# Another order of the tiles of local attention, layer norm and projections in a transformer block on one core

## The chip, the core and the metric

The kernel runs on one core of one Trainium2 chip. The metric is the device time of one execution in microseconds (us), lower is better; a kernel's time is the median of its runs.

## The reference, cut to what matters

The input is x, 32 batch entries of 512 tokens with 256 features, float32. Each entry passes through three stages: attention with 16 heads of 16 and low-rank additions to its weights, a residual and a layer norm; then a "light" branch, attention with 8 heads of 64 in windows of 64 tokens, each window looking at itself and its two neighbours; and a "heavy" branch on the 128 and 256 tokens that a router selects. The sum is normalized again.

```python
def first(x):                       # 16 heads of 16
    Q, K, V = (lora_linear(x, W, b, A, B) for W, b, A, B in qkv)
    attn = softmax(einsum('nqhd,nkhd->nhqk', Q, K) / sqrt(16))
    return lora_linear(einsum('nhqk,nkhd->nqhd', attn, V), Wo, bo, Ao, Bo)

x = layernorm(x + first(x))
light = local_attn(ln(x) * ln_w + ln_b, Wqkv, Wout_l)   # 8 heads of 64, windows of 64
iq, ikv = route(x, rt_q, 128), route(x, rt_kv, 256)     # 50 iterations and a top-k each
heavy = heavy_attn(x[iq], x[ikv], ...)
out = layernorm(x + light + where_selected(heavy, null_q))
```

## The kernel before

The kernel has three stages in a row: the repetitions with attention, first layer norm and light branch for all 32 entries (about 4400 us of the span), the routing, and the heavy branch. The change lies in the first.

`run(phases)` writes out a software pipeline. In one repetition four pieces of four different entries run interleaved: "load" projects queries and keys of one entry, "next" takes the row maxima of another's scores and its values, "cur" computes the softmax and its product with the values of a third, "prev" does everything behind that for a fourth: transposes to tokens, output projection, residual, layer norm, router scores, and the light branch. Thirty repetitions have the pieces next, cur and prev together; one more has cur and prev, the last prev only. Six repetitions stand in the body of a hardware loop.

A repetition has 64 steps, written (m, k) in the code, with step number 4m + k. Every engine walks the same 64 steps in program order and takes its share of each; they meet by semaphores. At every even step TensorE computes two sets of scores of the first attention: L891 ("cur"), which ScalarE exponentiates into probs (L549), and L904 ("next"), of which VectorE takes the negated row maximum (L646). L891 of an even step needs the probs of the last even step done, L904 the maximum of the last one, since each has one pair of PSUM banks. At the steps with k = 1 TensorE multiplies probs by values (L753). All else is "tiles", which `tiles_of(m, k, has)` hands out to the steps. A tile is a piece of TensorE work into one of three rotating PSUM banks, then one instruction or more of ScalarE or VectorE (`TAKEN_BY`) that takes it out. A tile's matmuls wait until the tile three places earlier in the order has been taken.

The tiles, with their TensorE lines:

- "tok" 0 to 3 (L769): attention output transposed to tokens, taken by VectorE with the division by the sum. "aT" 0, 1 (L773), and "y" 0, 1 (L778): output projection; VectorE adds the residual x_s (L682).
- "qk" 0 to 3 (L784): query and key projections, taken by ScalarE; GpSimd splits each in two parts (L489, L492), which SP writes to memory (`write_parts`). "v" 0, 1 (L789): values, taken by VectorE (L685).
- After y, VectorE takes the statistics (L718, L721), GpSimd computes the scales, VectorE writes the normalized x1 (L727) and does the router's eight dot products with sums (L734), called the routing reduce here. ScalarE scales x1 to xn (L606). "rt" (L794) transposes the reduce's sums; "xl" 0, 1 (L798) transpose xn, ScalarE and VectorE (L713) make the high and low parts xlT of it.
- "lp" 0 to 11 (L205 to L207): projections of the light branch.
- "S" 0 to 15: scores of the local heads, four for each pair of heads. "S early" (S 4p, S 4p+1) is the first half of a pair p, "S late" (S 4p+2, S 4p+3) the second. S late begins with L825. VectorE takes maxima (L657; L654 and L655), ScalarE exponentiates (L565) and sums up; VectorE's reciprocal (L707) stands at its own step, then GpSimd scales the probabilities of the two heads (L523, L526).
- "T" 0 to 15: transposes of those (the first half of a head begins with L846, the second with L849), taken by ScalarE when even (L597), by VectorE when odd (L697). "O" 0 to 3 (L866): the product with the values, "lz" 0, 1 (L874): the light output projection.
- "mx" (L764): transposed maxima, at steps 17, 33, 49 and 63.

SP issues all DMAs of a repetition in one fixed order, each behind its waits; GpSimd's work too is one queue: residual bias (L498), scales, four splits, then the local probabilities.

Steps 0 to 25 are called the head here, the four pairs begin at steps 26, 34, 42 and 50, and the tail is steps 58 to 63.

## Time and profile before

| | us |
|---|---|
| median of 3 runs | 5510.98 |
| lowest, highest | 5499.09, 5515.56 |
| the profiled execution | 5505.42 |
| its span, first to last instruction | 5503.7 |
| TensorE busy in the span | 4608.4 (84%) |
| VectorE busy | 3076.4 (56%) |
| ScalarE busy | 2572.9 (47%) |
| GpSimd busy | 1270.3 (23%) |

The granted clock of TensorE is 0.915 of full speed over the span. The rows are read like this: PE is TensorE's matmuls, PEld its weight loads, DVE is VectorE, ACT ScalarE, POOL GpSimd, SP the queue of the DMAs. In a timeline a row has start, length, engine, line, operation, output <- inputs, and in brackets how long the engine was idle before and which instruction released it. "f32 x4" at the end means four instructions in one row. A window's row has, per engine, the busy time in it and the count of instructions, then the granted clock, where 1.00 is 2.4 GHz and 0.50 is 1.2 GHz.

### The profile page before, as it was taken

The page shows a single profiled execution, that of the slowest core. Times are in us where ns is not written, and L with a number is a line of the kernel's source. Part 1 is how long each engine was busy: PE and PEld are TensorE (multiplying, and loading weights), DVE is VectorE, ACT ScalarE, POOL GpSimd, SP SyncE. Part 2 cuts the span into 40 slices and gives each one's busy share as a digit, 9 for nine tenths or more (in the row PEclk, how much of TensorE's full clock was granted, in tenths as well). Part 3 has the DMA queues.
Part 4 walks back from the last instruction along what each step waited for, and adds up shares of the span by engine and source line. Part 5 has one row for each costly group of instructions (what it writes and reads, how often), then busy time and mean ns, then how long its engine had stood idle before and what let it go on. Part 6 is the DMA issues. An engine that isn't in the chain of part 4 may idle for free. (4 is left out here: it accounts for less than half of the span.)

```text
span 5503.7 us, 77469 instructions
## 1 busy us (share of the span) xinstructions
PE 4608.4 (84%) x26936; PEld 2765.7 (50%) x26936; DVE 3076.4 (56%) x6178; ACT 2572.9 (47%) x5404; POOL 1270.3 (23%) x1361
## 2 busy tenths in 40 slices
PE   3888998888888988889888889898888606998898
PEld 1344444444444444444444444444444405877787
DVE  4555555555555555555565555555553355656666
ACT  0445555545555544555455555455555332433343
POOL 1122222222222222222122222222211102433333
PEclk7799999999999999999999999999999757999998
DMA  3211112111111111211121111112100001222121
GB/s 110 68 55 62 55 55 61 60 55 55 60 55 55 55 55 55 63 60 55 55 62 59 61 60 55 55 55 62 55 24 13 17 0 60 68 68 68 62 72 56
DMA packets 192687, 307.65 MB, mean 56 GB/s; under 512 B 40416, under 2 KB 80288, under 8 KB 192288
## 3 DMA queue, kind: packets, MB, share of 16 engines
q1 hardware_dynamic: 192288, 302.48, 17.5%
q8 instruction: 233, 3.82, 0.3%
q14 instruction: 166, 1.36, 0.1%
HBM read 182.52 MB, written 117.70 MB: 55 GB/s over the span
## 5 line engine op out<-in xcount | busy, mean ns | idle before, releaser
L646 DVE TENSOR_REDUCE nmax<-PS 128x2 f32<-128x1024 f32 x1024 | 1251.9, 1223 | 643.2 <-PE PS L904 628.4
L549 ACT ACTIVATE probs<-PS 128x1024 f32<-128x1024 f32 x1024 | 1049.3, 1025 | 703.1 <-PE PS L891 700.8
L891 PE MATMUL PS<-qs,ks 50*128 50x512 f32 x2048 | 561.0, 531 | 71.7 <-issue 32.5
L523 POOL TENSOR_TENSOR pl_two<-pl_two,recl 128x768 f32<-128x768 f32 x192 | 281.6, 1467 | 1356.6 <-DVE recl L707 1356.6
L753 PE MATMUL PS<-probs,vx 128*17 128x512 f32 x4096 | 586.9, 647 | 0.0
L904 PE MATMUL PS<-ks,qs 48*128 48x512 f32 x2048 | 467.4, 441 | 72.8 <-DVE nmax L646 55.4
L565 ACT ACTIVATE pl_two<-PS,nml 128x256 f32<-128x256 f32 (+1 forms) x768 | 333.7, 445 | 203.0 <-DVE nml L657 123.8
L891 PEld LDWEIGHTS PS<-qs,ks 50*128 50x128 f32 x2048 | 216.0, 202 | 382.5 <-issue 323.3
L697 DVE COPY qk<-PS 128x448 f32<-128x448 f32 x256 | 159.9, 625 | 309.4 <-PE PS L855 309.4
L498 POOL TENSOR_TENSOR xn<-xn,b_o 128x1024 f32<-128x1024 f32 x32 | 75.3, 2354 | 1011.7 <-DMA xn<-in_x_dram 1011.7
L866 PE MATMUL PS<-qk,vl 128*64 128x256 f32 (+1 forms) x2048 | 263.1, 406 | 40.4 <-DVE qk L697 19.4
L904 PEld LDWEIGHTS PS<-ks,qs 48*128 48x128 f32 x2048 | 226.5, 206 | 124.4 <-DVE nmax L646 95.8
L1249 ACT ACTIVATE ph<-PS,nmh 128x257 f32<-128x257 f32 x256 | 118.3, 475 | 316.7 <-DVE nmh L1280 316.7
L205 PE MATMUL PS<-xlT,wl 128*128 128x512 f32 x512 | 228.8, 447 | 38.9 <-DVE xlT L713 38.9
L874 PE MATMUL PS<-wlo,qkl 128*128 128x256 f32 x1024 | 228.6, 382 | 24.9 <-ACT qkl L599 24.9
L866 PEld LDWEIGHTS PS<-qk,vl 128*64 128x64 f32 x2048 | 173.3, 155 | 138.4 <-issue 48.5
L834 PE MATMUL PS<-qkl 64*128 64x256 f32 x1536 | 242.4, 421 | 0.0
L874 PEld LDWEIGHTS PS<-wlo,qkl 128*128 128x128 f32 x1024 | 192.3, 190 | 59.5 <-ACT qkl L599 35.1
L654 DVE TENSOR_REDUCE nml<-PS 128x1 f32<-128x256 f32 x256 | 107.5, 420 | 203.0 <-PE PS L834 203.0
L825 PE MATMUL PS<-qkl 64*64 64x128 f32 x1024 | 58.4, 295 | 193.2 <-ACT pl_two L565 140.3
L207 PE MATMUL PS<-xlT,wl 128*128 128x512 f32 x512 | 209.2, 409 | 0.0
L206 PE MATMUL PS<-xlT,wl 128*128 128x512 f32 x512 | 208.2, 407 | 0.0
(243 smaller groups left out, 9361.7 us busy)
## 6 DMA issues: line engine op xcount, KB each, us to landing
parts_d<-parts SPq DMA_DIRECT2D x256, 256.0 KB, 2.1
qs<-parts_d SPq DMA_DIRECT2D x768, 64.0 KB, 2.2
ks<-parts_d SPq DMA_DIRECT2D x768, 64.0 KB, 2.2
xT_s<-in_xT_dram SPq DMA_DIRECT2D x32, 512.0 KB, 4.0
xn<-in_x_dram SPq DMA_DIRECT2D x32, 512.0 KB, 3.9
norm_d<-xn SPq DMA_DIRECT2D x32, 512.0 KB, 2.6
light_d<-x SPq DMA_DIRECT2D x32, 512.0 KB, 3.0
norm<-norm_d SPq DMA_DIRECT2D x32, 512.0 KB, 4.6
```

Of the source, the lines that this page charges most:

```text
L205: nc.tensor.matmul(out_, a(LO), b(HI), start=start, stop=False)
L207: return nc.tensor.matmul(out_, a(HI), b(HI), start=False, stop=stop)
L523: nc.gpsimd.tensor_tensor(wide, wide, recl[:, h, 0:3].rearrange("p (j a) -> p j a", a=1) .broadcast_to([P, 3, 2 * P]), ALU.mult).then_inc( ...
L549: nc.scalar.activation(probs[:, 2 * (n % 4):2 * (n % 4) + 2, :], PS[:, 2:4, :], ACT.Exp).then_inc(s_p, 1)
L565: ins = nc.scalar.activation(to[:, 2 * P * j:2 * P * j + wide], b[:, 2 * P * (j % 2):2 * P * (j % 2) + wide], ACT.Exp, bias=nml[:, h, j:j ...
L646: nc.vector.reduce_max(top[:, u // 2 % 4, u % 2, :], PS[:, 0:2, :], AX.X, negate=True).then_inc(s_max, 1)
L753: ins = nc.tensor.matmul(PS[32 * r:32 * r + W1, PV_BANK, :], vx[par][:, t, 4 * hg + r, :], probs[:, (4 * m + r) % 8, :], start=t == 0, sto ...
L834: ins = nc.tensor.matmul(into[r][:, at_], q[r][:, j * P - WIN:j * P + WIN], k[r][:, (j - 1) * P:(j + 1) * P], start=False, stop=True, skip ...
L866: ins = nc.tensor.matmul(b[D2 * r:D2 * r + D2, first:last], vl[:, kb, D2 * (2 * n + r):D2 * (2 * n + r + 1)], pTl[:, 2 * r + kb // 2, from ...
L874: ins = nc.tensor.matmul(b[:, E * (t % 2):E * (t % 2) + E], alT[:, m, t * P:(t + 1) * P], wlo[:, m, :], start=m == 0, stop=m == M2 - 1)
L891: ins = nc.tensor.matmul(PS[:, 2 + a, :], ks[par][rows, slot, t * P:(t + 1) * P], qs[par][rows, slot, :], start=True, stop=True)
L904: ins = nc.tensor.matmul(PS[:, a, :], qs[1 - par][rows, slot, t * P:(t + 1) * P], ks[1 - par][rows, slot, :], start=True, stop=True)
```

## The change

`tiles_of` gets other places for nearly all tiles of "prev", and for those of "load" and "next":

- S late of each pair moves from its third to its fifth step (two steps back), the reciprocal from the fifth to the seventh, O by one step. T 4p moves from the seventh to the eighth step of the pair, T 4p+1 from the eighth to the first of the next pair, ahead of the next S early there. lp 10 and 11 move by one step each.
- tok, aT, y and the qk move ahead: y from step 8 to 6, the statistics from 8 to 6, x1 from 10 to 8, the routing reduce from 11 to 9, ScalarE's xn from 12 to 10, xl from 14, 15 to 12, 13, the lp from 17 to 24 now at 15 to 22.
- v 0 moves from step 11 to 9, v 1 from 12 to 14; rt from 13 to 16.
- SP's write of the router scores moves behind the four writes of the parts.

No instruction is added or removed. The new file's lines are three lower than the old one's from L421 on.

```diff
         p, step = divmod(at_ - 26, 8)
         if p >= 0:
             if p < 4 and step == 0:
+                if p:
+                    names.append(f"T {4 * p - 3}")
                 names += [f"S {4 * p}", f"S {4 * p + 1}"]
-            if p < 4 and step == 2:
+            if p < 4 and step == 4:
                 names += [f"S {4 * p + 2}", f"S {4 * p + 3}"]
...
-            if p < 4 and step in (6, 7):
-                names.append(f"T {4 * p + step - 6}")
+            if p < 4 and step == 7:
+                names.append(f"T {4 * p}")
...
-        for n, place in enumerate(((2, 3), (3, 0))):
+        for n, place in enumerate(((2, 1), (3, 2))):
             if (m, k) == place:
                 names.append(f"v {n}")
...
-                            if "prev" in has:
-                                sp.wait_ge(*taken(f, "rt"))
-                                sp.dma_start(seq(route_d, p - 1).rearrange("a r s -> (a r) s"), rsT).then_inc(s_route_out, 16)
                             if "load" in has:
                                 write_parts(1)
...
                                 write_parts(2)
                                 write_parts(3)
+                            if "prev" in has:
+                                sp.wait_ge(*taken(f, "rt"))
+                                sp.dma_start(seq(route_d, p - 1).rearrange("a r s -> (a r) s"), rsT).then_inc(s_route_out, 16)
...
-                                    if "prev" in has and 4 * m + k in (30, 38, 46, 54):
+                                    if "prev" in has and 4 * m + k in (32, 40, 48, 56):
...
-                                    if "prev" in has and (m, k) == (2, 3):
+                                    if "prev" in has and (m, k) == (2, 1):
```

VectorE in the head, from the addition of the residual to the second split of xlT. x is x1 or y, the ISA rows are the routing reduce. Before:

```order
L682 TENSOR_TENSOR x<-PS,xn 128x512 x2
L718 BN_STATS stats<-x 128x6 x4
L721 BN_AGGR mv<-stats 128x2 x4
L646 TENSOR_REDUCE nmax<-PS 128x2
L727 TENSOR_SCALAR x<-x,mv,sc 128x256 x4
L685 TENSOR_TENSOR vx<-PS,b_v 128x32x16
L734 ISA qkl,rs<-x,rt 128x256
...
L646 TENSOR_REDUCE nmax<-PS 128x2
L685 TENSOR_TENSOR vx<-PS,b_v 128x32x16
L646 TENSOR_REDUCE nmax<-PS 128x2
L713 TENSOR_TENSOR xlT<-oT,xlT 128x512
```

And now:

```order
L679 TENSOR_TENSOR x<-PS,xn 128x512 x2
L715 BN_STATS stats<-x 128x6 x4
L718 BN_AGGR mv<-stats 128x2 x4
L643 TENSOR_REDUCE nmax<-PS 128x2
L724 TENSOR_SCALAR x<-x,mv,sc 128x256 x4
L682 TENSOR_TENSOR vx<-PS,b_v 128x32x16
L731 ISA qkl,rs<-x,rt 128x256
...
L643 TENSOR_REDUCE nmax<-PS 128x2 x2
L710 TENSOR_TENSOR xlT<-oT,xlT 128x512
```

The rows ahead of the reduce read alike, but they stand two steps earlier: the first maximum behind the reduce is step 12's before and step 10's now. The second copy of values has gone from behind it.

TensorE at the same place, from the first value projection on. L891 (now L888) and L904 (now L901) are one even step's two scores. Before:

```order
L789 MATMUL PS<-w_v,xT_s 128x256 x4
L891 MATMUL PS<-qs,ks 128x512 x2
L904 MATMUL PS<-ks,qs 128x512 x2
L789 MATMUL PS<-w_v,xT_s 128x256 x4
L753 MATMUL PS<-probs,vx 17x512 x4
L794 MATMUL PS<-ident,rs 8x128
L891 MATMUL PS<-qs,ks 128x512 x2
L904 MATMUL PS<-ks,qs 128x512 x2
L798 MATMUL PS<-ident,xn 128x128 x8
```

And now:

```order
L786 MATMUL PS<-w_v,xT_s 128x256 x4
L888 MATMUL PS<-qs,ks 128x512 x2
L901 MATMUL PS<-ks,qs 128x512 x2
L888 MATMUL PS<-qs,ks 128x512 x2
L901 MATMUL PS<-ks,qs 128x512 x2
L795 MATMUL PS<-ident,xn 128x128 x4
L750 MATMUL PS<-probs,vx 17x512 x4
L795 MATMUL PS<-ident,xn 128x128 x4
```

The second value projection has gone from between two even steps, whose scores now follow each other.

TensorE at the start of the second pair: the second half of T (rows with L849 first), S early (L829, L834), the first half of the next T (L846 first). Before, from the values' matmuls of the first pair's last step:

```order
L753 MATMUL PS<-probs,vx 17x512 x4
L849 MATMUL PS<-ident,pl_two 128x128
L852 MATMUL PS<-ident,pl_two 128x128
L849 MATMUL PS<-ident,pl_two 128x128
L855 MATMUL PS<-ident,pl_two 128x64
L764 MATMUL PS<-ident,nmax 16x128
L891 MATMUL PS<-qs,ks 128x512 x2
L904 MATMUL PS<-ks,qs 128x512 x2
L829 MATMUL PS<-far,halves 128x512 x2
L834 MATMUL PS<-qkl 128x256 x4
```

And now, from just behind T 0:

```order
L761 MATMUL PS<-ident,nmax 16x128
L888 MATMUL PS<-qs,ks 128x512 x2
L901 MATMUL PS<-ks,qs 128x512 x2
L846 MATMUL PS<-ident,pl_two 128x128
L849 MATMUL PS<-ident,pl_two 128x128
L846 MATMUL PS<-ident,pl_two 128x128
L852 MATMUL PS<-ident,pl_two 128x64
L826 MATMUL PS<-far,halves 128x512 x2
L831 MATMUL PS<-qkl 128x256 x4
```

The second half of T stands behind the pair's first scores and ahead of S early.

## Rows read from the trace of the kernel before

**Rows 1.** The page: busy time of each engine, share of the span, instructions.

```profile
PE 4608.4 (84%) x26936; PEld 2765.7 (50%) x26936; DVE 3076.4 (56%) x6178; ACT 2572.9 (47%) x5404; POOL 1270.3 (23%) x1361
```

**Rows 2.** Windows: column names, one repetition, then its head and its pairs.

```profile
core 0: us, PE busy (x) PEld busy (x) DVE busy (x) ACT busy (x) POOL busy (x), PEclk, DMA share, GB/s
2072.90:2202.20 129.30, 114.92 (x675) 62.06 (x671) 74.44 (x127) 67.47 (x137) 28.61 (x33) 0.96 0.19 58
2072.90:2125.00 52.10, 48.32 (x236) 26.58 (x232) 32.92 (x62) 26.06 (x38) 14.18 (x17) 0.97 0.29 97
2125.00:2186.40 61.40, 52.27 (x359) 26.02 (x356) 35.09 (x56) 37.31 (x94) 14.43 (x16) 0.94 0.15 40
```

**Rows 3.** Groups by line, TensorE, 600 to 3900 us: busy, mean | idle before.

```profile
L825 PE MATMUL PS<-qkl 64*64 64x128 f32 x808 | 45.4, 291 | 151.0 <-ACT pl_two L565 110.1 <-ACT xn L565 40.9
```

**Rows 4.** Waits over the whole span: total us, times, longest.

```profile
POOL xn L498 <- DMA xn<-in_x_dram: 1011.7, 32, 60.1
...
DVE x L682 <- POOL xn L498: 73.2, 21, 6.2
```

**Rows 5.** Timeline of the head: start, length, engine, line, operation [idle before].

```profile
2086.45 2.35 POOL L498 TENSOR_TENSOR xn<-xn,b_o 128x1024 f32<-128x1024 f32 x1 [29.82 <-DMA xn<-in_x_dram]
...
2088.90 1.29 DVE L682 TENSOR_TENSOR x<-PS,xn 128x512 f32<-128x512 f32 x2 [2.68 <-POOL xn L498]
```

**Rows 6.** Timeline of the head, second part.

```profile
2096.46 0.42 DVE L734 CUSTOM_DVE_ANT_0 qkl<-x,rt 128x256 f32<-128x256 f32 x1
...
2097.35 0.69 POOL L489 CAST parts<-qk 128x512 fp32r<-128x512 f32 x1 [0.24 <-POOL sc L201]
...
2098.25 1.53 DVE L734 CUSTOM_DVE_ANT_0 qkl<-x,rt 128x256 f32<-128x256 f32 x1
...
2098.34 1.05 PE L753 MATMUL PS<-probs,vx 128*17 128x512 f32 x8
...
2100.74 1.21 DVE L646 TENSOR_REDUCE nmax<-PS 128x2 f32<-128x1024 f32 x1
...
2100.97 0.27 PE L794 MATMUL PS<-ident,rs 128*8 128x128 f32 x1 [1.57 <-DVE rs L734]
...
2108.04 0.47 PE L205 MATMUL PS<-xlT,wl 128*128 128x512 f32 x1 [1.33 <-DVE xlT L713]
```

**Rows 7.** Timeline of one pair (the third), first part.

```profile
2026.94 0.55 PE L891 MATMUL PS<-qs,ks 50*128 50x512 f32 x2
...
2027.79 1.22 DVE L646 TENSOR_REDUCE nmax<-PS 128x2 f32<-128x1024 f32 x1
...
2029.13 1.29 DVE L657 TENSOR_REDUCE nml<-PS 128x2 f32<-128x512 f32 x2
...
2031.94 0.45 PE L825 MATMUL PS<-qkl 64*64 64x128 f32 x8 [1.64 <-ACT xn L565]
2032.10 1.04 ACT L549 ACTIVATE probs<-PS 128x1024 f32<-128x1024 f32 x1
...
2033.16 1.05 PE L753 MATMUL PS<-probs,vx 128*17 128x512 f32 x8
```

**Rows 8.** Timeline of the same pair, second part, and the next two pairs' starts.

```profile
2035.47 1.22 DVE L646 TENSOR_REDUCE nmax<-PS 128x2 f32<-128x1024 f32 x1
...
2035.70 1.74 PE L866 MATMUL PS<-qk,vl 128*64 128x192 f32 x16 [0.29 <-ACT xn L565]
...
2036.60 0.19 DVE L707 RECIPROCAL recl<-suml 128x8 f32<-128x8 f32 x1
...
2037.37 0.50 PE L891 MATMUL PS<-qs,ks 50*128 50x512 f32 x2
...
2038.84 0.24 PE L846 MATMUL PS<-ident,pl_two 64*128 64x64 f32 x1 [0.74 <-POOL pl_two L526]
...
2039.49 1.05 PE L753 MATMUL PS<-probs,vx 128*17 128x512 f32 x8
...
2041.36 0.50 PE L891 MATMUL PS<-qs,ks 50*128 50x512 f32 x2
...
2057.11 0.56 PE L891 MATMUL PS<-qs,ks 50*128 50x512 f32 x2
```

More of the change, by code:

```diff
@@ L62, in tiles_of @@
     names = []
+    at_ = 4 * m + k
     if "prev" in has:
-        if m == 0:
-            names.append(f"tok {k}")
-        if m == 1 and k in (1, 2):
-            names.append(f"aT {k - 1}")
-        if (m, k) == (2, 0):
-            names += ["y 0", "y 1"]
-        if (m, k) == (3, 1):
-            names.append("rt")
-        if m == 3 and k >= 2:
-            names.append(f"xl {k - 2}")
-        if (4, 1) <= (m, k) <= (6, 0):
-            names.append(f"lp {LP_ORDER[4 * (m - 4) + k - 1]}")
-        p, step = divmod(4 * m + k - 26, 8)
+        names += {0: ["tok 0", "tok 1"], 1: ["tok 2"], 2: ["tok 3"], 4: ["aT 0", "aT 1"], 6: ["y 0", "y 1"],
+                  12: ["xl 0"], 13: ["xl 1"], 16: ["rt"]}.get(at_, [])
+        if 15 <= at_ < 23:
+            names.append(f"lp {LP_ORDER[at_ - 15]}")
+        p, step = divmod(at_ - 26, 8)
         if p >= 0:
             if p < 4 and step == 0:
+                if p:
+                    names.append(f"T {4 * p - 3}")
                 names += [f"S {4 * p}", f"S {4 * p + 1}"]
-            if p < 4 and step == 2:
+            if p < 4 and step == 4:
                 names += [f"S {4 * p + 2}", f"S {4 * p + 3}"]
-            if p == 0 and step in (1, 3, 4, 5):
-                names.append(f"lp {(8, 9, 10, 11)[(1, 3, 4, 5).index(step)]}")
-            if p < 4 and step in (6, 7):
-                names.append(f"T {4 * p + step - 6}")
+            if p == 0 and step in (1, 3, 5, 6):
+                names.append(f"lp {(8, 9, 10, 11)[(1, 3, 5, 6).index(step)]}")
+            if p < 4 and step == 7:
+                names.append(f"T {4 * p}")
+            if p == 4 and step == 0:
+                names.append("T 13")
             if p and step in (1, 3):
                 names.append(f"T {4 * p - 2 + step // 2}")
-            if p and step == 4:
+            if p and step == 5:
                 names.append(f"O {p - 1}")
@@ L92, in tiles_of @@
     if "load" in has:
-        for n, place in enumerate(((1, 0), (1, 3), (2, 1), (2, 2))):
+        for n, place in enumerate(((0, 3), (1, 1), (1, 3), (2, 0))):
             if (m, k) == place:
@@ L600, in _ @@
                                         ins.then_inc(c_act, 1)
-                                    if "prev" in has and (m, k) == (3, 0):
+                                    if "prev" in has and (m, k) == (2, 2):
                                         act.wait_ge(s_x1, T * (prevs + 1))
@@ L702, in _ @@
                                         ins.then_inc(c_dve, 1)
-                                    if "prev" in has and 4 * m + k in (30, 38, 46, 54):
-                                        n = (4 * m + k - 30) // 8
+                                    if "prev" in has and 4 * m + k in (32, 40, 48, 56):
+                                        n = (4 * m + k - 32) // 8
                                         dve.wait_ge(*taken(f, f"S {4 * n + 3}"))
@@ L708, in _ @@
                                                              suml[:, 2 * n:2 * n + 2, :].rearrange("p h j -> p (h j)")).then_inc(s_lrec, 1)
-                                    if "prev" in has and (m, k) in ((3, 3), (4, 0)):
-                                        n = m - 3
+                                    if "prev" in has and (m, k) in ((3, 1), (3, 2)):
+                                        n = k - 1
                                         dve.wait_ge(s_xhi, 2 * prevs + n + 1)
@@ L714, in _ @@
                                                                 ALU.subtract).then_inc(s_xlo, 1)
-                                    if "prev" in has and (m, k) == (2, 0):
+                                    if "prev" in has and (m, k) == (1, 2):
                                         dve.wait_ge(*taken(f, "y 1"))
@@ L722, in _ @@
                                         ins.then_inc(s_var, 1)
-                                    if "prev" in has and (m, k) == (2, 2):
+                                    if "prev" in has and (m, k) == (2, 0):
                                         dve.wait_ge(s_rstd, prevs + 1)
```

## The prediction

> **What bounds the kernel now.** I read the page first: TensorE is busy for 84% of the span and no other engine for more than 56% [rows 1]. Its 16% of idle time and its time at the low clock level are what an order of tiles can change. The windows say where that lies. One repetition (one batch entry) takes 129.3 us: the head (steps 0 to 25) 52.1 us with 48.3 busy, the four pairs of local heads (from step 26) 61.4 us with 52.3 busy, the tail 15.8 us [rows 2]. So the pairs hold 9 of the 14 idle us. Their granted clock is 0.94; since the clock has two levels, 1.2 and 2.4 GHz, 0.06 x 2 x 61.4 = 7.4 us of them ran at the low level. I read them as two stretches of 3.7 us, each of which costs a pair some 1.3 us (15.75 us with one against 14.42 without [rows 8]). The head's 0.97 gives 3.1 us, one stretch more.
>
> The idle time of the pairs is mostly one wait. The second half of the local scores (S late, L825) waits until ScalarE has exponentiated the first half, because it needs those PSUM banks: 151.0 us in the groups by line [rows 3], over 25 repetitions, 6.0 us each, and 1.64 us in the pair shown [rows 7]. In the head, VectorE ends last. The layer norm cannot begin before the residual is there: GpSimd waits for the input's DMA every time (32 of 32), and VectorE's y waits for GpSimd in 21 of 32 [rows 4].
>
> **The wait that goes.** With S late two steps on, its banks are free long before. That takes 6.0 us of waiting per repetition away. If nothing took its place the pairs would be at 55.4 us or, without their two slow stretches, lower. So I follow the pair's chain of dependences in its new order, from the durations of one pair [rows 7, 8], and ask what is late next. Zero is the start of the first scores at 2026.94.
>
> First half: the row maximum of the attention starts at 0.85 and takes 1.22. The transpose T 4p-3 now stands ahead of S early; a half of T takes 0.65 (2038.84 to 2039.49). S early's maximum, which began at 2.19, begins at 2.84. From it to the start of the next probs there are 2.97 us of ScalarE (2029.13 to 2032.10: four exponentials, then the copy of T), so probs start at 5.81 and end at 6.85. TensorE now has nothing between T 4p-1 and the next scores, which must wait for those probs: it arrives at about 5.9, so a **new wait of 1.0 us**.
>
> Second half: the scores start at 6.85, their maximum at 7.70, the maxima of S late at 8.92. TensorE goes on through scores (0.7), S late (1.22, 2031.94 to 2033.16) and O (1.67, 2035.70 to 2037.37) and begins the next scores at 10.44. Their maximum begins about 0.8 later, 11.2, and the reciprocal stands behind it on VectorE, 1.13 after it starts (2035.47 to 2036.60): 12.35. From the reciprocal to T 4p GpSimd takes 2.24 (2036.60 to 2038.84): 14.6. TensorE, with only scores and the values matmuls (1.0) left after O, is there at 12.1: a **new wait of 2.5 us** on L846 (L843 in the new file), where the pair shown had 0.74. The pair ends 0.65 later, at 15.25, 0.2 more where a maximum is transposed. The pair shown took 2041.36 - 2026.94 = 14.42 with its 0.2 and without a slow stretch. Applied to the old order, the same chain gives 14.4, so I trust it to 0.3 us.
>
> The first pair has value projections of the local attention instead of T and O; there the reciprocal moves behind such a copy too, and T 0 waits about 2.1 us: 15.45. Sum of the four at full clock: 15.45 + 15.25 + 15.45 + 15.25 = 61.4 us, as much as before with its slow stretches. Bounds of the unknown part, which is how often the clock falls: never gives 61.4; after each of four waits, at 1.2 us lost for each (the next pair, with a fall, took 2057.11 - 2041.36 = 15.75 against 14.42 [rows 8], and I take part of the 1.33 as absorbed by the later waits), 66.2. Before, two of three waits of 1.6 to 1.9 us were followed by a fall. The new ones are four of 2.1 to 2.5 us; at the same share 2.7 falls, 3.2 us. I take that: pairs 64.6, **+3.2 us**.
>
> [...]
>
> **The head.** y moves up two steps. That gains nothing: VectorE's add starts at 2088.90 and waited for GpSimd, not for TensorE: it begins when GpSimd's bias addition (2086.45 + 2.35) is done [rows 5]; the input's DMA is not moved. So the mean, variance and the normalized x1 come when they came. Only the routing reduce (L734, eight of them) gains, as the first value projection's copy ahead of it is ready 0.85 us sooner. It ran from 2096.46 to 2100.74, with one of its eight taking 1.53 instead of 0.42 [rows 6]. I let it end 0.8 sooner, 27.0 us after the repetition's start at 2072.9.
>
> What stands behind it on VectorE is the maximum of the attention scores of step 10, and TensorE's scores of step 12 need that bank. Before, that maximum came ahead of the reduce, and TensorE passed the reduce with v 1 (1.9), values (1.0, at 2098.34) and one pair of scores (0.7), waiting 1.57 for rt at the end [rows 6]. Now v 1 is behind it at step 14. TensorE reaches step 12's scores at 22.65 and starts their second part at 27.0 + 1.2 + 0.1 = 28.3, with 0.35 us of work in between: **5.3 us idle**, against 1.57, 0.35 and 1.33 (L205) before. From 28.3 the work to the first light projection is 0.3 + 0.5 + 1.0 + 0.5 + 0.7 + 1.9 = 4.9 us, plus 1.6 for the slow stretch that followed this wait before too, plus 0.3 for the last split of xlT: 35.1. Before, it started at 2108.04, 35.15, but with 1.84 us of work (scores, values, rt) done that now comes after. Head: **+1.8 us**. Steps 23 to 25, empty now, cost 0.1 at most, as scores and values there keep pace with a maximum of 1.22. Bounds: +0.3 if the reduce runs without the 1.5 us in which it shared time with GpSimd, +3.5 if the longer idle time brings a second slow stretch.
>
> **Edits at nothing.** T 13 moves to the tail, +0.65 there, and the waits of the tail stay: +0.6. rt at step 16 and its DMA behind the parts: ScalarE needs that DMA only at step 34. SP's load of xT and the first write of parts stand behind the wait for v 1, so they start some 9 us later (25.4 before, 34.9 by the walk above), and with them GpSimd's splits and the norm's DMA behind those. T 0 at step 33 and S 4 at step 34 are the first to need them, more than 30 us later (the pairs begin at 54); the light projections hide it. If that cover were gone, T 0 would wait by what is missing.
>
> **Sum.** 1.8 + 3.2 + 0.6 = 5.6 us per repetition. Thirty of them run with all three pieces; the last two, without maxima on VectorE, I set at zero (at most 10 us either way). 30 x 5.6 = 168. Against the profiled execution of 5505.4 us that is 5673; the median of the runs lies 6 us above it, and I say **5675 us**. The stage after the repetitions is untouched.
>
> **Rivals.**
> 1. *The clock stays up in the pairs.* For it: the pair shown waited 1.64 us and its period shows no fall. Against it: the new waits are longer. 30 x (1.8 + 0.6) = 72: 5580 us.
> 2. *Every new wait brings the clock down, and the head's twice.* [...] 30 x (1.8 + 1.6 + 4.8 + 0.6) = 264: 5770; without the second one in the head 5720.
> 3. *Faster: the reduce gets out of GpSimd's way and no wait costs clock.* The 1.53 us row lies over GpSimd's splits of parts, which begin at 2097.35 [rows 6]. If the reduce, 0.85 sooner, ended before it, the head would gain 1.5, and with the head's slow stretch gone (1.6): 1.8 - 1.5 - 1.6 + 0.6 = -0.7 per repetition, 5484 us. It decides at the reduce's end: 25.5 us or earlier after the repetition's start. Against it: GpSimd's splits start at 24.5 after the repetition's start, when five reduces at best are through. The skill's "GPSIMD Engine Reference", specifications, says that the interfaces to SBUF are shared with VectorE instructions that have two SBUF inputs, as the reduce has; the 1.53 agrees.
> 4. *No change*: the removed waits and the new ones weigh the same, 5490 to 5525.
>
> **How the numbers follow.** Forecast (two to four falls, head +1 to +3; 5625 to 5725) 0.62, rival 1 0.17, rival 2 beyond 5725 0.06, rival 3 0.08, rival 4 0.07. The range, 5560 to 5730, holds the forecast and rival 1, about 0.79. About 0.3% is what a measurement of this kernel can tell from no change: faster 0.08, same 0.07, slower 0.85.
>
> **What would show it.** In the new profile: L822 (S late) without a wait; L843 with 2 to 2.6 us of idle, four times per repetition, released by GpSimd; the scores of step 4 (L888) with about 1 us on probs; L901 with 4 to 5 us once per repetition on the maximum, none on rt; y's add still released by GpSimd; a repetition of 133 to 137 us. Wrong would be: a repetition at or under 129, L843's wait under 1 us, or the reduce's end before 25.5.

## The result and the profile after

The changed kernel takes 5849.15 us (median of 4 runs, 5844.74 to 5862.41) against 5512.01: a ratio of 1.062, interval 1.0595 to 1.0645. It is slower, as forecast, but by twice the forecast: 337 us instead of 164, and beyond the end of the range (5730).

The page of the changed kernel, span and busy times, which answer to [rows 1]:

```profile
span 5850.4 us, 77534 instructions
...
PE 4818.9 (82%) x26936; PEld 2806.3 (48%) x26936; DVE 3074.8 (53%) x6178; ACT 2552.6 (44%) x5404; POOL 1267.6 (22%) x1361
```

With the same 26936 matmuls TensorE is busy 210.5 us longer, and the span is 346.7 us longer. The other 136.2 us are idle. Over 30 repetitions that makes 7.0 us of longer matmuls and 4.5 us of idle time each, 11.6 us in all. The first lines to read are therefore not the waits but the windows. Here are the head, the pairs, the tail and the whole of one repetition, with the columns of [rows 2]:

```profile
2227.99:2287.15 59.16, 51.00 (x235) 27.30 (x231) 32.26 (x62) 25.75 (x38) 14.26 (x17) 0.88 0.25 86
2287.15:2354.24 67.09, 57.86 (x354) 27.73 (x351) 35.75 (x57) 36.32 (x93) 13.43 (x15) 0.85 0.13 37
2354.24:2371.50 17.26, 16.19 (x90) 9.92 (x89) 6.37 (x9) 4.65 (x6) 0.98 (x2) 0.90 0.00 1
2227.99:2371.50 143.51, 125.05 (x673) 64.95 (x669) 74.38 (x127) 66.72 (x137) 28.68 (x33) 0.87 0.17 53
```

The granted clock fell from 0.96 to 0.87. This repetition is 14.2 us longer than that of [rows 2], one of the longer ones: the head by 7.1, the pairs by 5.7, the tail by 1.5. TensorE is busy 125.05 us where it was 114.92.

The waits of the changed kernel, over the whole span, in total, times and longest:

```profile
PE PS L843 <- POOL pl_two L523: 212.4, 95, 2.9
...
PE PS L901 <- DVE nmax L643: 170.7, 58, 5.1
...
PE PS L843 <- POOL xn L523: 76.4, 32, 2.4
...
PE PS L888 <- ACT probs L546: 49.6, 59, 1.5
PE PS L202 <- DVE xlT L710: 48.7, 32, 2.8
```

S late (L822 now, L825 in [rows 3]) is not among the larger waits any more. In its place stands the wait of T 4p on GpSimd, 289 us over 127 times, and the head's scores wait on the row maximum. That is the exchange which the prediction described.

The head, timeline of the same repetition, TensorE and VectorE; what answers to [rows 5, 6]:

```profile
2245.13 1.29 DVE L679 TENSOR_TENSOR x<-PS,xn 128x512 f32<-128x512 f32 x2 [5.25 <-POOL xn L495]
...
2245.88 1.98 PE L781 MATMUL PS<-xT_s,w_k 128*128 128x512 f32 x4 [1.23 <-DVE x L679]
...
2254.54 1.51 DVE L731 CUSTOM_DVE_ANT_0 qkl<-x,rt 128x256 f32<-128x256 f32 x1
...
2255.99 1.21 DVE L643 TENSOR_REDUCE nmax<-PS 128x2 f32<-128x1024 f32 x1
...
2257.25 0.80 PE L901 MATMUL PS<-ks,qs 48*128 48x512 f32 x2 [4.44 <-DVE nmax L643]
...
2259.02 1.91 PE L750 MATMUL PS<-probs,vx 128*17 128x512 f32 x8
...
2263.06 3.78 PE L786 MATMUL PS<-w_v,xT_s 128*128 128x256 f32 x8
...
2266.88 0.69 DVE L682 TENSOR_TENSOR vx<-PS,b_v 128x512 f32<-128x512 f32 x1 [2.48 <-PE PS L786]
2267.49 0.68 DVE L710 TENSOR_TENSOR xlT<-oT,xlT 128x512 fp32r<-128x512 f32 x1
```

The reduce ends at 2256.0, 28.0 us after the start of the repetition; the scores behind it wait 4.44 us. Everything TensorE then does takes double: the values' matmuls 1.91 us (1.05 in [rows 6]), v 1 3.78 where v 0, at the same shapes, took 1.99. Two windows show the clock there (busy time of TensorE, granted clock, DMA share, GB/s):

```profile
2253.00:2256.50 3.50, 0.00 (x0) 0.55 0.00 0
2256.50:2270.50 14.00, 11.77 (x40) 0.63 0.15 42
```

0.55 and 0.63 mean 0.9 x 3.5 + 0.74 x 14 = 13.5 us at 1.2 GHz. Finer windows put them in one stretch, 2253.35 to 2267.00, which begins 0.5 us into the wait of 4.44 and ends 9.7 us after it. The kernel before has 3.4 us at this place in the repetition of [rows 2]. This repetition is one of the worst: of 26 such waits between 600 and 4300 us, all of 4.1 to 4.4 us, 3 had a stretch of 13.6 us and 23 one of 6.8. The next two repetitions, with waits of 4.41 and 4.14 us there, took 139.8 and 141.7 us.

The second half of the third pair, TensorE and VectorE, with the S early of its first half; what answers to [rows 7, 8]:

```profile
2320.47 0.50 PE L888 MATMUL PS<-qs,ks 50*128 50x512 f32 x2
...
2322.45 2.08 PE L831 MATMUL PS<-qkl 64*128 64x256 f32 x8
...
2328.87 0.56 PE L888 MATMUL PS<-qs,ks 50*128 50x512 f32 x2
...
2332.49 0.50 PE L888 MATMUL PS<-qs,ks 50*128 50x512 f32 x2
...
2333.27 1.23 DVE L643 TENSOR_REDUCE nmax<-PS 128x2 f32<-128x1024 f32 x1 [1.20 <-PE PS L901]
2334.41 0.19 DVE L704 RECIPROCAL recl<-suml 128x8 f32<-128x8 f32 x1
...
2336.65 0.24 PE L843 MATMUL PS<-ident,pl_two 64*128 64x64 f32 x1 [2.44 <-POOL pl_two L523]
...
2337.41 0.50 PE L888 MATMUL PS<-qs,ks 50*128 50x512 f32 x2
```

The order of the chain is that of the prediction, with the reciprocal behind the attention's maximum and T 4p behind GpSimd. From the second scores (2328.87) to the next (2332.49) it is 3.62 us (forecast 3.59), to the maximum 0.78 (0.8), to the reciprocal 1.14 (1.13), to T 2.24 (2.24), to the pair's end 0.76 (0.65, with a transposed maximum 0.85). The first half took 8.40 us instead of 6.85, with 2.08 for the matmuls of its S early. Windows of TensorE, the four pairs one by one, then the low stretch of the third:

```profile
2287.15:2303.62 16.47, 14.57 (x90) 1.00 0.00 1
2303.62:2320.47 16.85, 14.41 (x90) 0.80 0.35 96
2320.47:2337.41 16.94, 14.50 (x91) 0.80 0.16 47
2337.41:2354.24 16.83, 14.39 (x89) 0.80 0.01 2
```

```profile
2321.50:2328.50 7.00, 7.00 (x30) 0.51 0.00 0
```

0.80 of 16.9 us means 6.8 us at 1.2 GHz in each of the pairs two to four; the first has none. Each lies behind the wait of T 4p at the end of the pair ahead; the one behind the fourth wait falls to the tail.

### The profile page after: what moved, and what is told of

The parts are those of the page before. It is cut to its first block and busy times, and to the rows that moved or that the text cites. A ratio compares the mean times of both kernels' runs of the same rounds, so it can differ in the third digit from the quotient of the medians.

```text
span 5850.4 us, 77534 instructions
## 1 busy us (share of the span) xinstructions
PE 4818.9 (82%) x26936; PEld 2806.3 (48%) x26936; DVE 3074.8 (53%) x6178; ACT 2552.6 (44%) x5404; POOL 1267.6 (22%) x1361
## 5 line engine op out<-in xcount | busy, mean ns | idle before, releaser
L750 PE MATMUL PS<-probs,vx 128*17 128x512 f32 x4096 | 653.8, 716 | 0.0
L888 PE MATMUL PS<-qs,ks 50*128 50x512 f32 x2048 | 565.9, 542 | 96.5 <-ACT probs L546 49.6
L901 PE MATMUL PS<-ks,qs 48*128 48x512 f32 x2048 | 474.9, 454 | 188.1 <-DVE nmax L643 170.7
L888 PEld LDWEIGHTS PS<-qs,ks 50*128 50x128 f32 x2048 | 213.6, 202 | 460.7 <-issue 356.8
L901 PEld LDWEIGHTS PS<-ks,qs 48*128 48x128 f32 x2048 | 228.3, 214 | 227.6 <-DVE nmax L643 202.9
L831 PE MATMUL PS<-qkl 64*128 64x256 f32 x1536 | 319.8, 536 | 0.0
L594 ACT ACTIVATE qk<-PS 128x448 f32<-128x448 f32 x256 | 140.1, 547 | 398.2 <-PE PS L849 398.2
L202 PE MATMUL PS<-xlT,wl 128*128 128x512 f32 x512 | 224.6, 439 | 48.7 <-DVE xlT L710 48.7
L694 DVE COPY qk<-PS 128x448 f32<-128x448 f32 x256 | 158.6, 619 | 192.8 <-PE PS L852 192.8
L863 PE MATMUL PS<-qk,vl 128*64 128x256 f32 (+1 forms) x2048 | 238.4, 378 | 10.1 <-DVE qk L694 10.1
L654 DVE TENSOR_REDUCE nml<-PS 128x2 f32<-128x512 f32 x256 | 164.9, 686 | 136.5 <-PE PS L831 131.3
L486 POOL CAST parts<-qk 128x512 fp32r<-128x512 f32 x128 | 81.1, 633 | 694.8 <-DMA parts_d<-parts 571.0
L843 PE MATMUL PS<-ident,pl_two 64*128 64x64 f32 x192 | 52.1, 271 | 212.4 <-POOL pl_two L523 212.4
L831 PEld LDWEIGHTS PS<-qkl 64*128 64x128 f32 x1536 | 170.7, 248 | 76.1 <-issue 44.3
```

Source lines behind the costliest of these rows:

```text
L202: nc.tensor.matmul(out_, a(LO), b(HI), start=start, stop=False)
L654: ins = nc.vector.reduce_max(nml[:, h, 0:2], b.rearrange("p (j c) -> p j c", j=2), AX.X, negate=True)
L750: ins = nc.tensor.matmul(PS[32 * r:32 * r + W1, PV_BANK, :], vx[par][:, t, 4 * hg + r, :], probs[:, (4 * m + r) % 8, :], start=t == 0, sto ...
L831: ins = nc.tensor.matmul(into[r][:, at_], q[r][:, j * P - WIN:j * P + WIN], k[r][:, (j - 1) * P:(j + 1) * P], start=False, stop=True, skip ...
L863: ins = nc.tensor.matmul(b[D2 * r:D2 * r + D2, first:last], vl[:, kb, D2 * (2 * n + r):D2 * (2 * n + r + 1)], pTl[:, 2 * r + kb // 2, from ...
L888: ins = nc.tensor.matmul(PS[:, 2 + a, :], ks[par][rows, slot, t * P:(t + 1) * P], qs[par][rows, slot, :], start=True, stop=True)
```

## Experiments

The theory was: the waits are as predicted, and the rest of the loss is TensorE at the low clock level behind them. The rivals were a cause in one single edit (the place of v 1, the head alone), and that the waits cost by themselves whatever the clock does.

### The two parts apart

`pairs_only` has the new order of the local attention with the old head; `head_only` the new head with the old pairs. Of `head_only`, against the changed kernel:

```diff
-            if p < 4 and step == 4:
+            if p < 4 and step == 2:
                 names += [f"S {4 * p + 2}", f"S {4 * p + 3}"]
...
-            if p < 4 and step == 7:
-                names.append(f"T {4 * p}")
...
+            if p < 4 and step in (6, 7):
+                names.append(f"T {4 * p + step - 6}")
...
-                                    if "prev" in has and 4 * m + k in (32, 40, 48, 56):
+                                    if "prev" in has and 4 * m + k in (30, 38, 46, 54):
```

> The pairs in the new order (S late two steps on, the reciprocal, T and O with it), the head as before. Theory 'low clock': the four new waits of about 2.4 us on GpSimd each bring the clock down, so the pairs and the tail cost what they cost in the changed kernel's trace, 67.1 + 17.3 against 61.4 + 15.8: +7.2 us in each of 30 repetitions, about 5730 us, granted clock of the pairs near 0.86. Rival 'the head does it': the head's stall cools TensorE for what follows, and the pairs alone cost only the +3.8 us that the prediction gave them: 5625 us, clock 0.93.

> The head in the new order (layer-norm chain two steps up, v 1 and rt later, the write of the router scores later), the pairs as before. Theory 'low clock': the 4.4 us wait for the maximum of step 10 stays and the head takes 59 us instead of 52: +7.1 us in each of 30 repetitions, about 5725 us. Rival 'the head as predicted': +1.8 us each, 5566 us.

Measured: `pairs_only` 5805.12 us (ratio 1.0549, 1.0516 to 1.0582), `head_only` 5643.99 (1.0256, 1.0224 to 1.0287). Both parts lose. Against the kernel before, 5499.57 us beside them, they cost 306 and 144 us, and together 337, not 450: they don't add. `head_only` shows the same two waits in the head as the changed kernel, so they come from the head's order and not from the pairs (timeline, TensorE; its L897 and L198 are the scores and the first light projection):

```profile
2296.06 0.80 PE L897 MATMUL PS<-ks,qs 48*128 48x512 f32 x2 [4.40 <-DVE nmax L639]
...
2304.89 0.47 PE L198 MATMUL PS<-xlT,wl 128*128 128x512 f32 x1 [1.47 <-DVE xlT L706]
```

### Work put into the waits

If the low level makes the loss, matmuls that nobody uses, placed where TensorE waits anyway, must make the kernel faster. `fill_waits` adds, to the changed kernel, two matmuls of 512 columns ahead of the wait of each T 4p and four ahead of the wait of step 12's scores. Their output is overwritten.

```diff
+                                    if n % 4 == 0 and curs:
+                                        for _ in range(2):
+                                            nc.tensor.matmul(b, ident[:, :], w_q[:, :, :].rearrange("p c e -> p (c e)"), start=True, stop=True)
                                     pe.wait_ge(s_lnorm, 2 * (H2 * prevs + h + 1))
...
+                                        if "prev" in has and u == 6:
+                                            place = at[f, "xl 0"]
+                                            pe.wait_ge(*at_place(place - 3))
+                                            for _ in range(4):
+                                                nc.tensor.matmul(bank(f, "xl 0"), ident[:, :], w_q[:, :, :].rearrange("p c e -> p (c e)"), start=True, stop=True)
```

> The changed kernel plus matmuls whose result is overwritten: two of 512 columns ahead of each wait of T 4p for GpSimd (some 1.9 us in a 2.4 us wait) and four ahead of the wait of step 12's scores for the maximum (some 3.8 us in a 4.4 us wait). No dependence changes. Theory 'low clock': about 8 of the 11.5 us that a repetition lost are matmuls at the low level after these waits, so they come back: near 5610 us, granted clock 0.93 or more in the repetitions. Rival 'the waits themselves': the chain through VectorE, ScalarE and GpSimd sets the time, not TensorE's clock: 5849 within 20 us. In between tells the shares.

Measured: 5680.6 us, 1.0322 (1.0207 to 1.0438; its two runs were 5654.77 and 5706.43). More work on the bounding engine, and 169 us less (156 if each is held against the kernel before as measured beside it): about half of the loss is gone. The added work shortens no dependence; what it changes is the clock, 0.936 over the span instead of 0.873. TensorE's busy time on its page:

```profile
PE 4863.1 (86%) x27608; PEld 2825.6 (50%) x27608; DVE 3080.5 (54%) x6178; ACT 2553.0 (45%) x5404; POOL 1267.7 (22%) x1361
```

The added matmuls take 4 x 1.98 us in the pairs of 27 repetitions (`curs` leaves out the first one of each run) and 3.70 us in the head of 30, some 325 us in all, and the busy time rose by 44.2 us only; the rest, about 280, is what all other matmuls gained. Two repetitions of its trace follow, the added matmuls of the pairs (L841):

```profile
2216.39 1.98 PE L841 MATMUL PS<-w_q,ident 128*128 128x512 f32 x4
...
2233.20 1.98 PE L841 MATMUL PS<-w_q,ident 128*128 128x512 f32 x4
...
2250.13 1.98 PE L841 MATMUL PS<-w_q,ident 128*128 128x512 f32 x4
...
2351.47 1.99 PE L841 MATMUL PS<-w_q,ident 128*128 128x512 f32 x4
...
2366.66 1.98 PE L841 MATMUL PS<-w_q,ident 128*128 128x512 f32 x4
...
2381.96 1.98 PE L841 MATMUL PS<-w_q,ident 128*128 128x512 f32 x4
```

In the first repetition these two pairs each had 3.4 us at the low level and lasted 16.81 and 16.93 us; in the second neither had any, and they lasted 15.19 and 15.30. The prediction's 15.25 and 15.45 for such pairs at full clock are right to 0.15. The second repetition, with no low stretch anywhere, took 131.8 us, the changed kernel 140.9 on average (129.3 + 11.6).

`fill_T_only` leaves out the second of the two edits and so fills the pairs' waits only.

> The changed kernel with the overwritten matmuls only ahead of the four waits of T 4p for GpSimd; the head keeps its 4.4 us wait. Theory 'each long wait has its own low stretches': the pairs keep only about 1 us per repetition at the low level, the head its 7 to 14 us, so of the 170 us that both fills brought back about 110 come from here: 5740 us. Rival 'the head's wait cools the whole repetition': hardly anything comes back without its fill, 5800 or more.

Measured: 5761.78 us, 1.0473 (1.0434 to 1.0512), 87 us under the changed kernel. The other 81 us come with the four matmuls in the head, so that by the medians one wait there is worth about as much as the four of the pairs; the two runs of `fill_waits`, 52 us apart, leave that rough.

### The place of v 1

`v1_step11` moves the second value projection back ahead of the step whose scores wait.

```diff
-        for n, place in enumerate(((2, 1), (3, 2))):
+        for n, place in enumerate(((2, 1), (2, 3))):
```

> The changed kernel with the second value projection at step 11 instead of 14, ahead of the scores that wait. Theory: its 1.9 us fill part of the 4.4 us wait, and the last split of xlT no longer stands behind its copy on VectorE (1.5 us wait of L202): -3.1 us in each of 30 repetitions, 5755 us, and down to 5680 if the low stretch of the head shortens too. Rival: the place of v 1 does not matter since the reduce ends when it ends and xl follows it: 5830 or more.

Measured: 5873.38 us, 1.0673 (1.064 to 1.0706), where 5755 was expected: a miss. TensorE, timeline of one repetition:

```profile
2262.01 0.54 PE L901 MATMUL PS<-ks,qs 48*128 48x512 f32 x2 [3.46 <-DVE nmax L643]
2269.25 0.76 PE L202 MATMUL PS<-xlT,wl 128*128 128x512 f32 x1 [2.41 <-DVE xlT L710]
```

The 1.9 us of v 1 did fill idle time: the scores' wait shrinks by 1.0 us, and the 0.88 us on probs just ahead of it is gone. But the first light projection waits 0.9 longer, 2.41 us, as the last split of xlT now stands behind a maximum that starts at 2266.89, and starts at 2268.03 itself. Moving v 1 back gives nothing; why it even costs 24 us more is not shown.

### The reciprocal ahead of the maximum

In the pair's chain the reciprocal stands behind a maximum of 1.2 us that it doesn't need. One step earlier it is ahead of it. `after_recip` is the changed kernel with that, `before_recip` the kernel before (steps 29, 37, 45, 53), `pairs_recip` is `pairs_only` with it.

```diff
-                                    if "prev" in has and 4 * m + k in (32, 40, 48, 56):
+                                    if "prev" in has and 4 * m + k in (31, 39, 47, 55):
-                                        n = (4 * m + k - 32) // 8
+                                        n = (4 * m + k - 31) // 8
```

> The changed kernel with the reciprocal of the pairs one step earlier on VectorE, ahead of the maximum of the attention scores. Nothing else moves. By the chain of the prediction the wait of T 4p is what stands between exponentials and T: the reciprocal starts when the exponentials end (11.0 instead of 12.3 us after the pair's start), so T 4p's wait falls from 2.4 to 1.2 us. Theory 'the chain, then the clock': 1.2 us in four places and the low stretches with it, 20 to 35 us of them per repetition at half cost: 5849 - 30 x (4.8 + 3) = 5615, and 5705 if only the waits shrink. Rival: the maximum behind it comes later by as much and holds the next scores: 5830 or more.

> The kernel before with its reciprocal one step earlier on VectorE (steps 29, 37, 45, 53), ahead of the maximum instead of behind it. T 4p's wait of 0.74 us on GpSimd goes, S late's stays. Theory: 0.5 to 0.7 us in four pairs, 2.5 us per repetition: 5500 - 75 = 5425 us, ratio 0.986. Rival: the maximum is pushed back by 0.4 us and holds the next scores, or the reciprocal waits for ScalarE and holds VectorE: 5500 or more.

> The new order of the pairs with the old head (as in pairs_only, 5805 us), and the reciprocal one step earlier, ahead of the attention's row maximum. Theory A: the loss of the whole change is made of two parts that add. after_recip (both parts, reciprocal moved) took 5554 us; the whole change without that took 5849 and pairs_only 5805, so the new head is worth 44 us beside the new pairs and 144 us alone (head_only 5644 against 5500). Without the new head this gives between 5554 - 144 = 5410 and 5554 - 44 = 5510; I take 5430. If so, late scores at two steps later are worth something by themselves once the reciprocal does not stand behind a maximum, and this beats the old order (5500 to 5512) by 1% or more. T 4p (the first half of the transposes) waits 1.4 us. Theory B: the place of late scores is worth nothing, and only the reciprocal counts: 5500, as before_recip's gain of 100 us comes from the shorter wait behind the old order alone.

Measured: `after_recip` 5554.03 us, 1.0078 (1.0055 to 1.0102); `before_recip` 5403.97, 0.9821 (0.9792 to 0.9851); `pairs_recip` 5411.11, 0.9841 (0.9815 to 0.9868). One instruction of each pair, moved by one step, gives the changed kernel 295 us back and `pairs_only` 394. A pair of `after_recip`, VectorE and TensorE:

```profile
2439.43 0.20 DVE L704 RECIPROCAL recl<-suml 128x8 f32<-128x8 f32 x1 [1.26 <-ACT pl_two L562]
2439.55 1.18 DVE L643 TENSOR_REDUCE nmax<-PS 128x2 f32<-128x1024 f32 x1
...
2441.68 0.24 PE L843 MATMUL PS<-ident,xn 64*128 64x64 f32 x1 [1.38 <-POOL xn L523]
...
2449.22 0.49 PE L888 MATMUL PS<-qs,ks 50*128 50x512 f32 x2 [1.21 <-ACT probs L546]
...
2455.88 0.25 PE L843 MATMUL PS<-ident,pl_two 64*128 64x64 f32 x1 [1.38 <-POOL pl_two L523]
```

A pair is 14.20 us (2441.68 to 2455.88), and T 4p waits 1.38 us where it waited 2.44. Now the wait of 1.0 to 1.2 us on probs is seen, which the prediction described and which the slow matmuls had covered in the changed kernel. The page of `after_recip` splits the gain:

```profile
span 5554.6 us, 77534 instructions
...
PE 4624.9 (83%) x26936; PEld 2743.1 (49%) x26936; DVE 3081.0 (55%) x6178; ACT 2557.3 (46%) x5404; POOL 1270.5 (23%) x1361
```

The span is 295.8 us shorter; 194.0 of it is busy time of the same 26936 matmuls, only 101.8 idle time. In the repetition shown the clock was at the low level for 10.2 us, all in the head and none in the pairs.

`before_recip` beats both kernels, and late scores two steps later are worth nothing against it (`pairs_recip` is within 0.2%, inside the intervals). Of the two theories for `pairs_recip`, that of two parts holds for its number: 5554 - 144 = 5410. The new head costs 143 us beside the mended pairs, as it does alone.

### Work put into the old order's waits

`before_recip_fill` tries the filling on the best order: a matmul of 512 columns ahead of rt's wait and one of 256 ahead of each S late. The second overwrites a bank of "next" and so waits for its maximum.

```diff
+                                    if curs:
+                                        nc.tensor.matmul(b, ident[:, :], w_q[:, :, :].rearrange("p c e -> p (c e)"), start=True, stop=True)
                                     pe.wait_ge(s_rt, prevs + 1)
...
+                                    if late and "next" in phases[f][2]:
+                                        pe.wait_ge(s_max, 32 * nexts + 15 + 4 * pair)
+                                        nc.tensor.matmul(PS[:, 0, 0:E], ident[:, :], w_q[:, 0, :], start=True, stop=True)
```

> The last one plus overwritten matmuls in two waits: 512 columns ahead of rt's wait for the routing reduce, and 256 columns ahead of S late once the maximum has freed the first scores' bank. Theory 'low clock': before had 8.7 us at the low level per repetition, in stretches of 3.4 us that follow the waits of 1.6 to 1.9 us; with the waits cut to about 0.6 and 1.2 us two of three such stretches go, 3 us each repetition: 5335 us. Rival: such short waits can't be filled without holding what stands behind them, so as before_recip or slower.

> before_recip with one matmul of 512 columns more, overwritten by the next, ahead of rt's wait in the head. before_recip_fill, which had this and a second one ahead of the late scores, took 5580 us, 176 more than before_recip. Theory A: the second one did that, since it waited itself for the maximum; this one alone lies inside a wait of 1.6 us and keeps TensorE at work, so the time is 5404 us or up to 60 less. Theory B: this one alone costs what the two did, because it delays rt (0.2 us at full clock, 0.4 at the low one) and what follows: 5410 to 5580.

Measured: `before_recip_fill` 5580.1 us, 1.015 (1.0116 to 1.0185); `before_recip_rtfill`, with the first of the two alone, 5409.65, 0.9841 (0.9806 to 0.9876). The second one did the harm. Its own wait is no shorter than the one it should fill, 1.53 us on average against 1.51 (128 waits of S late, 192.8 us, in `before_recip`). Waits of TensorE over the span:

```profile
PE PS L821 <- DVE nmax L646: 183.2, 120, 1.7
```

The first one gains nothing: 5410 against 5404. The wait for rt fell from 60.9 to 30.4 us over the span, but that of the first light projection rose from 47.9 to 76.0, so the idle time moved and did not go. In these runs a fill helped where it lay in a wait and neither waited itself nor left a longer wait behind it.

### The routing reduce behind the maximum

What is left of the head's loss is the maximum of step 10 behind the reduce, or v 1's copy ahead of the last split of xlT. `after_reduce` and `after_recip_reduce` take the first away alone.

```diff
-                                    if "prev" in has and (m, k) == (2, 1):
+                                    if "prev" in has and (m, k) == (2, 3):
```

> The changed kernel (5849 us) with this second edit alone. Theory A: 60 to 150 us under it, 5700 to 5790 us, with the wait of the scores at most 2.5 us where it was 4.4. Theory B: 5820 to 5860 us.

> The changed order with the reciprocal one step earlier (after_recip, 5554 us, which still has the 4.4 us wait of the scores in the head) and the routing reduce two steps later, at step 11 behind the attention's row maximum of step 10. Theory A: what is left of the loss is the head's wait, because that maximum stands behind the reduce; with it ahead, TensorE passes the reduce with one more pair of scores and the transposes of xn (2 to 3 us of work), and a low stretch goes: 2 to 5 us in each of 30 repetitions, 5404 to 5494 us, as good as pairs_recip (5411) with the old head. Theory B: the place of the reduce is worth nothing in the head, as in pairs_recip_reduce and before_recip_reduce (0.2% and 0.1% under theirs); the rest of the loss is in v 1 behind it and the last part of xlT: 5530 to 5560 us.

Measured: `after_reduce` 5762.51 us, 1.0491 (1.0453 to 1.0529), 87 under the changed kernel; `after_recip_reduce` 5434.21, 0.9883 (0.9853 to 0.9913), 120 under `after_recip`. The head of the latter, VectorE and TensorE:

```profile
2308.62 1.21 DVE L643 TENSOR_REDUCE nmax<-PS 128x2 f32<-128x1024 f32 x1
...
2315.32 0.59 PE L901 MATMUL PS<-ks,qs 48*128 48x512 f32 x2 [1.78 <-DVE nmax L643]
...
2320.85 0.47 PE L202 MATMUL PS<-xlT,wl 128*128 128x512 f32 x1 [1.47 <-DVE xlT L710]
```

The 4.4 us wait is 1.78 now, and the low stretch in this head 3.4 us. The 1.47 us wait for xlT stands as it was. So 120 of the 143 us that the new head costs beside the mended pairs hung on the order of the reduce and one maximum; 23 us are left (5434 against 5411) for v 1's copy and all else in the head, if such parts add, which those of the first experiment did not.

The same idea on the old head: the reduce one step later, behind the maximum of step 12, and rt at step 16.

```diff
-        if (m, k) == (3, 1):
+        if (m, k) == (4, 0):
             names.append("rt")
...
-                                    if "prev" in has and (m, k) == (2, 3):
+                                    if "prev" in has and (m, k) == (3, 0):
```

> The old order with the reciprocal one step earlier (before_recip, 5404 us) and the same move of the routing reduce and rt as in pairs_recip_reduce. Theory A: 60 to 120 us under before_recip, 5285 to 5345 us, since rt's wait and the low stretch behind it go. Theory B: the wait only moves to the maximum behind the reduce, 5390 to 5420.

> As pairs_recip, and the routing reduce one step later, so that the attention's row maximum of step 12 stands ahead of it on VectorE, with its transpose rt three steps later (16 instead of 13). Theory A: the wait for rt (1.57 us in the kernel before) and that of the maxima behind the reduce go, and with them one stretch at the low clock: 2 to 4 us in each of 30 repetitions, 60 to 120 us under pairs_recip. Theory B: the reduce, now 1.2 us later, delays the next maximum and the copy of values behind it instead, and TensorE waits there as long: the time of pairs_recip within 0.5%.

Measured: 5396.7 us, 0.9824 (0.9798 to 0.985), and 5400.2, 0.9821 (0.9788 to 0.9855), each within 0.2% of the kernel without the move. 60 to 120 us were expected by the one theory, nothing by the other, and the second holds. `before_recip`, `before_recip_reduce` and `pairs_recip_reduce` can't be told apart; about 5400 us is the best of this study, 1.8% under the kernel before.

## Why the prediction was wrong in its size

The step that failed is the price of the clock, in both of its terms: 1.2 us for each fall in the pairs, where the runs showed 1.5 to 1.6, and 1.6 us for one stretch in the head, where the same matmuls lost 4.7 in the repetition read. The waits themselves came as forecast, but for some 1 us in the first pair and two dependences in the head.

**What bounds the kernel, and what goes.** The wait at S late is gone, as forecast, and it was replaced by the ones forecast.

**The new waits in the pairs.** Right: forecast 2.1 and 2.5 us four times on GpSimd, measured 1.90 and 2.44; the full-clock pairs of `fill_waits` (15.19, 15.30) confirm the chain.

**The first pair** was 16.47 us at full clock, forecast 15.45: a miss of 1.0. The prediction said that the reciprocal moves behind a copy of local values there, but took too little for it. VectorE's maximum starts at 2298.46, 11.3 us into the pair, as forecast; then the copy waits for its matmuls and the reciprocal starts 2.16 us after the maximum, where it is 1.14 in the other pairs.

**The clock in the pairs.** Forecast were 2.7 falls behind four waits; measured are four behind four in this repetition, three in the pairs and one in the tail. Between 600 and 4150 us of the trace 89 of 98 waits of T 4p (1.90 or 2.44 us) have a stretch at the low level that begins in them or less than 3 us behind. The size failed too: 1.2 us each was taken from the 3.4 us stretches of the kernel before, with a part absorbed. Both figures came from one repetition, and the whole trace of before said otherwise. There 34 of 82 waits of S late of 1.6 to 1.9 us were followed by a stretch, not two of three, and 19 of the 34 were 6.8 us long. Windows of TensorE in the kernel before, a pair with no stretch, the next one with such a stretch (from S late to S late), and the stretch:

```profile
2403.64:2417.67 14.03, 11.35 (x89) 1.00 0.42 110
2417.67:2434.11 16.44, 14.55 (x89) 0.79 0.19 50
2419.60:2426.40 6.80, 6.80 (x32) 0.50 0.28 76
```

A stretch of 6.8 us made such a pair 1.8 us longer there (16.44 against 14.62 at the same place of other repetitions), one of 3.4 us 1.5 (15.53 against 14.02). In the changed kernel the stretches are 6.8 us, and the pairs two to four took 16.85, 16.94 and 16.83 against 15.25, 15.45 and 15.25 in the forecast: 1.6, 1.5 and 1.6. In all the pairs took 67.09 us where 61.4 + 3.2 was forecast; 66.2 was the bound. Rival 2, with a fall after every wait and two in the head, had the count of the pairs right and was still 79 us short (5770). The Trainium skill ("TensorE: Matmul & The Clock Gate", section "HAM oscillation — how this bites in real kernels") has a loop whose tiles each end in a DMA wait of some 3 to 5 us and each start at the low clock. The waits here are shorter, 1.90 and 2.44 us, and in this repetition a low stretch follows each of the four all the same.

**The head.** This was the largest miss: +7.1 us in the repetition shown, forecast +1.8. Its parts:
- The low stretch. From the waiting scores to the first light projection the prediction took 4.9 us of work, 1.6 for one stretch and 0.3 for the split of xlT: 6.8. It was 11.06 (2257.25 to 2268.31). The same matmuls took 9.6 us instead of 4.9, nearly double, so 3.1 us more than the term. In the next repetition, with 6.8 us at the low level, the same stretch of work took 8.6 us.
- An overlooked dependence, 1.2 us: the last split of xlT stands behind v 1's copy on VectorE, and v 1 is now the last work ahead of the light projections. The prediction looked at what was queued behind the reduce, but not at what was queued behind v 1's copy.
- 1.0 us from the residual's DMA. The residual addition starts 17.1 us after the repetition's start, not 16.0, as SP's issue of x comes 10.6 instead of 9.6 us after it. So the reduce ended at 28.0, not at 27.0. L781 waits 1.23 us for the residual's bank at that place.

The waits themselves were right: the scores' 4.44 us and 0.88 on probs just ahead, together 5.3, as forecast. The reduce's 1.5 us row over GpSimd's splits stayed, which rules out rival 3 as said (it decided at 25.5).

**The tail** was +1.5 instead of +0.6; it holds the low stretch behind the last T 4p's wait, 0.90 in its window, for which the prediction had no term.

**The sum.** 5.7 + 7.1 + 1.5 = 14.3 in this repetition, 11.6 on average, against 5.6. The page splits the average into 4.5 of idle time and 7.0 of longer matmuls. The forecast had 3.2 us of clock in the pairs, but 2.6 of such loss (two stretches of 1.3) in the pairs before, and 1.6 in the head on both sides: 0.6 us more from the clock, and 5.0 of idle time. The idle time was about right; 7.0 us stand where 0.6 was. With the clock up by added matmuls a repetition took 131.8 us, 2.5 more than the 129.3 of the kernel before, which has some 10 us at the low level in it; so at the same clock the new order costs more than 2.5.

**Still open.** Why the two parts cost 450 us apart and 337 together is not shown. Nor is what makes the low stretches 3.4 us long at one place and 6.8 to 13.6 at another, with waits of like length, nor why some waits have none.

## What to carry to other kernels

When the engine that bounds a kernel is TensorE, price each new wait twice, as idle time and as matmuls at the low level behind it, and take share and length of such stretches from the whole trace, not from one repetition. Here it was the larger part (7.0 of 11.6 us). When a step is moved on one engine, read what stands ahead of and behind it in that engine's order: a reciprocal of 0.2 us behind a maximum that it does not need cost 295 us, and in the old order 103 (5507 to 5404). Before a new order of the large tiles is tried, such short instructions on which another engine's chain hangs should be put ahead of long ones.

## What the runs showed of the hardware that was not expected

Waits of 1.90 to 2.44 us on TensorE were each followed by 3.4 to 6.8 us at 1.2 GHz in the repetition read, beginning 1.8 us after the wait's end in the pair shown; the one of 4.44 us had 13.6 us in one repetition and one of 4.41 had 6.8 in the next. Waits of 1.38 us in the same place seldom had one: 9 of 59 in `after_recip` and 7 of 68 in `pairs_recip` (600 to 4150 us), where the changed kernel had 89 of 98. A stretch of 3.4 us lengthened a pair of `fill_waits` by 1.6 us, and one of 6.8 us a pair of the changed kernel by about as much; that the slow work there also covers the wait on probs is a likely reason. Some 325 us of added matmuls on the bounding engine made the kernel 169 us faster, where they lay in waits.
